# One-hots with a PSUM operand in the edge layers of a graph network kernel

## The edit

In the edge layers the two one-hots are no longer one-source comparisons but two-source operations: the comparison comes first, and the second operation, `bypass`, passes its result by the second source, which is the group's own PSUM bank `ps[:, at.s, :]`. Its contents do not matter. Since VectorE now reads the bank, it waits until ScalarE has read group G-2 out of it (`s_h1`), and TensorE writes group G there only behind `s_hot`, as before. A memset in the set-up fills the last 128 columns of the first two banks, and the count of set-up steps grows by one.

```diff
--- before.py
+++ after.py
@@ -439,7 +439,7 @@
         GP_PAD, GP_ALL = 3, 9
         SLOTS = LG
 
-        PV_CONST = 13
+        PV_CONST = 14
         PV_FULL = PV_CONST + 2
         PV_WIN0 = PV_FULL + 2
         PV_START = PV_WIN0 + 4
@@ -1421,6 +1421,7 @@
             pv(v.memset(zeros[:, :], 0.0))
             pv(v.tensor_scalar(lane_f[:, :], pidx[:, :], 1.0, None, ALU.add))
             pv(v.tensor_scalar(pidx_up[:, :], pidx[:, :], float(P), None, ALU.add))
+            pv(v.memset(flat[:, CB * P:1024], 0.0))
             assert pv(v.memset(table[:, NB * P:], 0.0)) == PV_CONST
 
             dve.wait_ge(s_last, 16)
@@ -1559,9 +1560,11 @@
                     at = Lt(l, i, k)
                     dve.wait_ge(s_two[at.k], 16 * (at.n + 1))
                     dve.wait_ge(s_p1, at.G - 1 + SLOTS)
-                    v.tensor_scalar(hot_t[at.s][:, 0, :], locs[at.k], pidx[:, 0:1], None, ALU.is_equal)
-                    v.tensor_scalar(hot_t[at.s][:, 1, :], locs[at.k], pidx_up[:, 0:1], None, ALU.is_equal
-                                    ).then_inc(s_hot, 1)
+                    dve.wait_ge(s_h1, at.G + 1)
+                    v.scalar_tensor_tensor(out=hot_t[at.s][:, 0, :], in0=locs[at.k], scalar=pidx[:, 0:1],
+                                           in1=ps[:, at.s, :], op0=ALU.is_equal, op1=ALU.bypass)
+                    v.scalar_tensor_tensor(out=hot_t[at.s][:, 1, :], in0=locs[at.k], scalar=pidx_up[:, 0:1],
+                                           in1=ps[:, at.s, :], op0=ALU.is_equal, op1=ALU.bypass).then_inc(s_hot, 1)
                     if l == 0:
                         if at.j == 0:
                             dve.wait_ge(s_endc[at.h], 16 * (at.n + 1))
```

## The program it belongs to

```python
def _edge_conv(x, src, dst, W1, b1, W2, b2, n_nodes):
    xi = x[dst]
    xj = x[src]
    m = jnp.concatenate([xi, xj - xi], axis=-1)
    h = jax.nn.relu(m @ W1 + b1) @ W2 + b2
    agg = jax.ops.segment_max(h, dst, num_segments=n_nodes)
    return jnp.where(jnp.isfinite(agg), agg, 0.0)
# three of these, with a relu between them, then
x = _layernorm(x + conv3(relu(conv2(relu(conv1(x))))))
# relational layer: row = src + n * rel, inv = 1 / count(row)
msg = x[dst] * inv[row][:, None]
agg = segment_sum(msg, row).reshape(r, n, e)
x = _layernorm(x + relu(einsum('rij,rnj->ni', weights, agg)))
```

## Baseline

| | |
|---|---|
| median of 3 executions | 9618.12 us (9596.58 to 9622.49) |
| the profiled execution | 9607.98 us, its span 9606.1 us |
| mean granted TensorE clock | 0.908 of full speed |
| first, second, third edge layer (gathers L834) | about 156 to 2358, 2533 to 4796, 4948 to 7177 us |
| relational gathers (L891) | 7408 to 9540 us |

### Its profile

How to read it: one execution, slowest core, us unless ns; L and a number is a source line. 1 busy time by engine, 2 the same in 40 slices (tenths; PEclk the granted TensorE clock), 3 DMA queues, 4 the chain that set the end, 5 groups by cost and what they waited for, 6 DMA issues and landing times. The chain is left out here.

```text
span 9606.1 us, 159944 instructions
## 1 busy us (share of the span) xinstructions
PE 6722.9 (70%) x41098; PEld 5264.4 (55%) x41098; DVE 4648.1 (48%) x9610; ACT 4896.4 (51%) x11866; POOL 7060.4 (73%) x7196
## 2 busy tenths in 40 slices
PE   6777777876677777777767777778768555555555
PEld 5665656665555666566555656656653343333333
DVE  4555555555466555555435444444446333333334
ACT  2444444443344444444424444444445777777776
POOL 4777777776777777777777777777774777777775
PEclk9999999999899999999989999999999777777777
DMA  5555555654455555565545565556657222222222
GB/s 142 153 153 154 153 153 153 153 155 133 120 149 150 151 149 151 149 149 149 155 120 142 163 156 160 161 154 153 156 142 265 54 54 54 54 54 54 54 54 67
DMA packets 896156, 1259.78 MB, mean 131 GB/s; under 512 B 185847, under 2 KB 601079, under 8 KB 895270
## 3 DMA queue, kind: packets, MB, share of 16 engines
q1 hardware_dynamic: 650494, 784.23, 26.5%
q0 software_dynamic: 230048, 471.99, 21.8%
q10 hardware_dynamic: 15408, 0.88, 0.1%
HBM read 834.14 MB, written 424.01 MB: 131 GB/s over the span
## 5 line engine op out<-in xcount | busy, mean ns | idle before, releaser
L834 POOL DMA_INDIRECT agg<-tab_b,agg x5136 | 5109.6, 995 | 1596.4 <-issue 1523.0
L968 PE MATMUL ps<-tab_a 128*128 128x128 f32 x20544 | 3090.0, 285 | 2.8 <-issue 2.8
L968 PEld LDWEIGHTS ps<-tab_a 128*128 128x128 f32 x20544 | 2883.2, 202 | 3.5 <-issue 3.5
L1590 DVE TENSOR_TENSOR_SCAN agg<-agg,ps 128x512 f32<-128x512 bf16 x1284 | 1639.7, 1277 | 2159.3 <-PE ps L975 2158.2
L966 PE MATMUL ps<-ident,agg 128*128 128x128 f32 x5136 | 1482.7, 289 | 1701.4 <-DMA agg<-tab_b,agg 1577.7
L1279 ACT ACTIVATE agg<-ps 128x512 f32<-128x512 f32 x1284 | 766.6, 597 | 3604.2 <-PE ps L968 3596.7
L891 POOL DMA_INDIRECT work<-z_tab,work x1708 | 1611.7, 944 | 576.1 <-issue 498.3
L1163 PE MATMUL ps<-tab_a,work 128*128 128x256 f32 x3416 | 1231.5, 523 | 912.4 <-DMA work<-z_tab,work 631.1
L966 PEld LDWEIGHTS ps<-ident,agg 128*128 128x128 f32 x5136 | 754.0, 147 | 1936.0 <-issue 1349.2
L1270 ACT ACTIVATE tab_a<-tab_a 128x256 f32 x5136 | 1713.6, 404 | 50.8 <-issue 41.1
L1163 PEld LDWEIGHTS ps<-tab_a,work 128*128 128x128 f32 x3416 | 843.4, 258 | 1300.6 <-DVE tab_a L2035 1107.9
(11 more groups left out here) (251 smaller groups left out, 2978.9 us busy)
## 6 DMA issues: line engine op xcount, KB each, us to landing
agg<-row_two SPq DMA_DIRECT2D x1284, 256.0 KB
scan_rows<-agg SPq DMA_DIRECT2D x1284, 256.0 KB
agg<-tab_b,agg POOLq DMA_INDIRECT x5136
z_tab<-tab_a SPq DMA_DIRECT2D x84, 512.0 KB, 3.7
work<-z_tab,work POOLq DMA_INDIRECT x1708, 2.5
tab_b<-work SPq DMA_DIRECT2D x42, 448.0 KB, 3.1
work<-in_x SPq DMA_DIRECT2D x26, 448.0 KB, 5.3
z_tab<-work SPq DMA_DIRECT2D x14, 512.0 KB, 3.9
```

What stands on the lines that cost most here:

```text
L834: g.indirect_dma_start(rows[k][:, t, :], None, tab_b, bass.IndirectOffsetOnAxis(ap=idx[at.h][:, at.j * GT + t:at.j * GT + t + 1], axis=0)) ...
L968: last = mm(to, tabs[at.s][:, t, h * P:(h + 1) * P], hot_t[at.s][:, h, t * P:(t + 1) * P], start=False, stop=(h == 1))
L1590: v.tensor_tensor_scan(scan[at.s], cuts[at.k], ps[:, 2 + at.s, :], scan[1 - at.s][:, GT * P - 1:GT * P], ALU.min, ALU.max).then_inc(s_scan, 1)
```

## Timing with the edit

Run time went down by 1.2%.

The changed kernel takes 9507.08 us (median of 4 executions, 9484.52 to 9524.02), before 9620.31 us: a ratio of 0.9884 with a 95% interval of 0.9857 to 0.9912. It is faster by 113 us. Predicted were 9455 us in a range of 9405 to 9505, so the result lies 52 us above the forecast and 2 us above the range's upper end. The profiled execution took 9484.52 us.

What follows compares the result with a forecast made beforehand. GpSimd's edge-row gathers were taken as the bound, 4.98 us per group. From 9608 us, 156 us of freed holds came off and 1 us of small things was added, giving 9453; 2 for the median's lean made 9455 us, range 9405 to 9505.

Steps and rivals of the forecast that it cites:

- Part 1, the hold: Edge layers: two-source one-hots with a PSUM operand no longer stretch GpSimd's gathers, 156 us of 261 us gained.
- Part 2, what stays: The other 105 us of stretched gathers, mostly from the second layer's sort, stay untouched; none counted.
- Rival C: Gathers meet the sort's and ranking's operations at other moments; the remaining 105 us grow to 158: 9506 us, chance 8%.
- The quiet stretch as a measure: Third layer's quiet last part: gathers 27 ns over 944, used for second and third layers, 92 us together.
- Part 3: One-hots on VectorE slow from 488 to 680 ns, 493 us more VectorE work, 0.0 us of the path.
- Part 4: The one-hots' new wait for ScalarE's read (L1279) of the PSUM bank two groups earlier: taken at nothing.
- A: The new one-hots hold the port too, loss growing with the square of length: 9755 us, slower; chance 4%.
- B: The new one-hots run at the scan's pace, 1277 ns each, costing 146 us in sorting steps: 9599 us; chance 3%.
- E: The one-hots' second source is dropped and the fast form kept: 9608 us; chance 1%.
- F: L1582, one source in SBUF, holds the port too; 31 us of the first layer's 63 stay: 9484 us; chance 3%.
- D: Part of the loss left with the sort is the one-hots': 9400 us, or 9347; chance 15% for below 9425.

Runs made afterwards that it cites:

- sbuf_source: The changed kernel with both one-hots' second source taken from the table in SBUF instead of the PSUM bank: 9794.5 us, ratio 1.0186 to before.
- wait_only: The kernel before with only the added wait for ScalarE's read: 9607.98 us, ratio 1.0002.
- before_gap: The kernel before, with VectorE waiting between the sort's operations of one stage until the one before has ended: 9610.15 us, ratio 1.0003.
- gap: The changed kernel with VectorE waiting between the sort's operations of one stage until the one before has ended: 9445.0 us, ratio 0.9831.
- again2: The changed kernel unaltered, run a third time: 9497.48 us, ratio 0.9886.
- delay5: The changed kernel with five tiny copies of 128x1 before each 1024-wide pair of the sort: 9582.74 us, ratio 0.9975.
- delay: The changed kernel with two tiny copies of 128x1 before each 1024-wide pair of the sort: 9474.55 us, ratio 0.9865.

## Review

### Why the prediction was wrong

**The bound.** Right. In all these kernels GpSimd's gathers set the pace, and the time follows their sum. VectorE took 628 us more and nothing of it showed.

**Part 1, the hold.** Right, and shown by sbuf_source. The first layer gave 64 us (63 predicted), the third 46 to 47 (46 predicted). In the second the one-hots held 32 to 40 us by the table above (46 predicted).

**Part 2, what stays.** This is the step that failed: "The change doesn't touch it, so I count none of it." The sort's operations are as they were, but what they take from the gathers isn't: it was 73 to 81 us with the old one-hots and is 97 to 121 us without them, a rise of 31 us on the mean, where the prediction had nothing. That takes most of what the freed one-hots gave back in this layer. Rival C had this mechanism and, with 9506 us, nearly the measured 9507. That it came so near is in part luck: its 53 us were a guess, half of the 105, and more than the sort's share rose in any pair of profiles (16 to 48). It got 8%, since I took the sort's loss for chance meetings that would go either way. They aren't free of the change: of the 1024-wide pairs, 36 and 43 of 116 began 0.5 to 0.7 us behind a gather in before and wait_only (33 in before_gap), and 14, 13 and 10 in the three profiles of the changed kernel. Just ahead of a gather, by 0.05 to 0.1 us, began 1 and 5 in before and wait_only, but 10, 14 and 22 in the changed kernel. There the pair holds 1.8 to 1.9 us on the mean in the changed kernel, mostly through both operations; the 6 in before and wait_only held 1.0 us each, so it isn't the starting point alone. In gap the 8 pairs at this point hold 1.0 us each. That the shift comes from the one-hots' no longer pushing the gathers to fixed places behind themselves is my reading and was only argued. That holds through a boundary are a large part of what the sort took more is shown by the table above and by gap, which ends them and with them the rise.

**The quiet stretch as a measure.** The 27 ns from the third layer (46 us a layer) stood up in the third, which gave 47. For the second it was 6 to 14 us too much. The larger error is the missing term of opposite sign, the sort's 31 us: 9453 + 31 and the 6 to 14 give 9490 to 9498, where the three profiled executions took 9471 to 9500.

**Part 3.** 726 and 740 ns in place of 680, and 628 us of VectorE in place of 493. No effect on the time.

**Part 4.** Right: 42.0 us in three waits, where the one-hots had waited 45.2 us for TensorE, and wait_only at 1.0002.

**The spread.** I gave the runs 10 us. The changed kernel's executions spread from 9471 to 9524 us, and its three profiles differ mainly in the second layer. The changed kernel with a delay of two copies, with the cut in four or with gaps spread over 5 to 15 us; but again2 spread over 4, so a small spread by itself proves nothing. A range that took rival C in at its number had to reach beyond it.

**Rivals.** A fell with the first layer's 944 ns, and sbuf_source showed that its price (9755) was of the right order: 9795. B fell with 726 ns, and E too, since the fast form took 488. F's price of 31 us fell: in the first layer, with L1585 (L1582 before) in its old form, the mean is 944, and all that is held there is 1 us. D, which had less than 9425 us, fell with the time.

**Still open.** Why a waiting gather is let in at some boundaries without a gap and not at others: in the changed kernel nearly all of the gathers held through the pair asked 0.1 to 0.2 us into its first operation, and the other held ones were let in between the two; in delay5 no held one was. No run varied the gap: there is only none and a full wait. Why the change moves the pair's starting point is open too.

### What to carry to other kernels

Where GpSimd's gathers set the pace, the VectorE operations that hold them are on the path, however idle VectorE is. Here these were above all the operations with two sources in SBUF and the 128x512 comparisons from bf16 to f32; a slower form with one source in PSUM made the faster kernel. A run of such operations without a pause can hold a gather through all of them. A wait between them costs 0.12 us of an idle VectorE and lets the gather in; it paid where holds crossed boundaries (50 us or more in the changed kernel) and gave nothing where few did (the kernel before). And when a stall is removed on the engine that sets the pace, the collisions that remain are not the old ones: they have to be counted anew, and priced in both directions.

### What the runs showed of the hardware

- A gather of 128 rows of 512 B takes 0.94 us of GpSimd and 0.30 us to the next. It asks for something about 0.13 us after its start (0.94 - 0.81); if VectorE holds it, it ends 0.81 to 0.82 us behind VectorE's end, whichever operation holds (L1563, L1678, L1681, L1685).
- A 128x512 operation of bf16 from SBUF and f32 from PSUM takes 726 to 740 ns and holds nothing; with the second source in SBUF it takes 735 to 744 ns and holds. The bf16 to bf16 comparisons of 128x128, of 280 ns, hold next to nothing, though they have one source in SBUF as the one-hots had: of the 323 gathers of the first layer that asked during one, none was stretched by more than 0.07 us.
- Without a wait the next VectorE operation begins 80 to 90 ns before the end of the one before; with a wait it begins 30 to 40 ns after it. The Trainium skill ("SBUF — State Buffer", section "SBUF: two separate sides") describes a lock that is held for one whole instruction. The traces agree on a single instruction (the gather ends 0.81 us behind its end), and show besides that a gather can be kept out across several, through eight in a row (2.43 us of a gather's 3.37).
- More work on VectorE made a kernel faster (delay, two copies, 9475 from 9497), and a little more of the same made it 100 us slower than that (delay5).
